# Down projection with int4 levels as stationary weights, scaled and summed at eviction

## The chip, the cores and the metric

The kernel runs on one core of a Trainium2 chip. The metric is the device time of one execution in microseconds. Beside the timed runs there is one profiled execution, whose trace gives the start, length and wait of each instruction on the five engines: TensorE (PE; its weight loads are PEld), VectorE (DVE), ScalarE (ACT), GpSimd (POOL) and SyncE (SP), which issues the DMAs.

## What is computed

The reference is one block of a model for 2 sequences of 512 tokens and 512 channels: a state-space mixer, then a feed-forward network (FFN), each between layer norms with a residual. The change touches the last product of the FFN only, and the norm behind it:

```
Wg, Wu, Wd = dequant(gate_q, gate_s), dequant(up_q, up_s), dequant(down_q, down_s)
h = silu(x @ Wg.T) * (x @ Wu.T)          # [2, 512, 1792]
y = h @ Wd.T                             # down projection, [2, 512, 512]
x2 = x2 + layernorm(y)
```

`dequant` takes levels from -8 to 7 and one scale for each output row and each group of 128 inputs: W[o, i] = q[o, i] * s[o, i // 128]. Everything is to be of float32 accuracy.

## The kernel before

TensorE multiplies in a reduced float32 format, so a float32 operand is split into a high and a low half (names ending in `_hi` and `_lo`), and a product of two split operands is three matmuls (`split_product`, L424 to L427): high by high, high by low, low by high. Integer levels from -8 to 7 are exact in the high half alone.

The work runs in one stream. Up to about 905 us come the mixer and its output; the FFN follows, and its order is written out by hand in one instruction list for each engine.

**Gate and up** (`hidden`, L608). The 1792 hidden channels make 14 tiles `i` of 128; a tile has 4 groups of 128 inputs. The levels are the stationary weights and the tokens the moving operand: channels lie on partitions, 1024 tokens along the free axis. As the scale belongs to the channel and the group of inputs, each group of four matmuls (two batches, high and low half of x) goes to a PSUM pair of two banks of its own, and at eviction it is scaled by a value per partition and summed in SBUF. For the gate and for up, ScalarE and VectorE share the evictions (`evict`, L834 on ScalarE and L1328 on VectorE, whose instruction is L1336); POOL adds, multiplies and makes the low half of h (`add_gate`, `product`, `low_half`). The result is `h_hi`, `h_lo` [channel, token].

**Down** (`down`, L630). Here h is the stationary operand, 128 tokens at a time, and the dequantized weights are the moving one: token tile `t` (8 of them) by 512 output channels, accumulated in bank `t` over all 14 hidden tiles. Each (i, t) is a `split_product`, so 14 x 8 x 3 = 336 matmuls. The eight banks hold the whole output, and nothing leaves PSUM in the stage. The weights are made for each `i`: SP loads the levels and the scales, the latter copied to all partitions (`load_down`, L399); VectorE multiplies (`dequant_down`, L1311); ScalarE rounds to the high half (`split_down`, L819, instruction L826); POOL subtracts for the low half (`split_down`, L996, instruction L999). The buffers hold four tiles of weights and two of levels. Between these, VectorE runs `finish_x2` (L1352) for each of the eight token tiles of the residual: a 128x1 product (L1355) and an addition in place over 128x512 (L1358).

**The end.** The tiles i = 12 and 13 are interleaved by token tile, so bank 0 is done first. For each token tile VectorE takes the moments from PSUM (`moments`, L1055: bn_stats, bn_aggr, plus EPS), POOL makes the reciprocal root (`power`, L893, instruction L896), VectorE a shift (L1370), ScalarE normalizes from PSUM into `f_g` (L884), and POOL (L1005) or VectorE (L1375), by turns, adds it to the residual `oacc`; SP stores.

Each engine works its list in order; a wait of one instruction holds all behind it on that engine.

Of the kernel before, what the change touches and what calls it, by code (L numbers as in the profile page):

```python
# [5 lines left out]
F32 = mybir.dt.float32  # L6
F32R = mybir.dt.float32r
# [54 lines left out]

def part_done(i):

    return max(p for p, (f, _) in enumerate(PARTS) if f == i) + 1
# [17 lines left out]
def mixer_and_ffn(nc, x, win, wdt, wo, parg, hpar, consts, gu_q, gu_s, dn_q, dn_s, out):  # L83
# [5 lines left out]
    with ExitStack() as ctx:  # L89
# [20 lines left out]
        sb("to_512_bytes", [P, 56], F32)  # L110
# [35 lines left out]
        f_s = sb("f_s", [P, 2 * DM], F32, ffn)  # L146
        f_hi = sb("f_hi", [P, 2, 2 * DM], F32R, ffn)
        f_lo = sb("f_lo", [P, 2, 2 * DM], F32R, ffn)
# [5 lines left out]
        h_lo = sb("h_lo", [P, FT, T], F32R, ffn)  # L154
        ffn.close()
# [37 lines left out]
        f_w, f_hi_done, f_lo_done = (sem(n) for n in ("f_w", "f_hi_done", "f_lo_done"))  # L193
# [102 lines left out]

        cumf = cumb[:].rearrange("p s h i -> p (s h i)")
# [17 lines left out]
        def _(sp):  # L315
# [50 lines left out]
            def body(g):  # L366
                for b, c, u, q, more, gn, bn in steps(g):
                    if c < NC - 2:
                        load_cum(g, b, c + 2, u, q + 2)
                        load_ecum(g, b, c + 2, u)  # L370
                    elif more:
                        load_cum(gn, bn, c + 2 - NC, u + 1, q + 2)
                        load_ecum(gn, bn, c + 2 - NC, u + 1)
                    st = b * NC + c
                    if not last_group(g):
                        for n in range(NTILE):
                            if SPLIT_AT[n] == st + 1:
                                load_w(g + 1, n)
                        if st == 0:
                            load_wo(g + 1)  # L380
                    elif st in (1, 2):
                        for t in (2 * st - 2, 2 * st - 1):
                            sp.wait_ge(ip_done, (NU - 1) * NTILE + t + 1)
                            load_x(t)
                    elif st == NC:
                        sp.wait_ge(ip_done, NU * NTILE)
                        sp.dma_start(f_sc[:], gu_s).then_inc(s_fsc, 16)
                        load_f(0)
# [34 lines left out]
        def _(pe):  # L423
# [206 lines left out]
            def down(i, t):  # L630
                tok = slice(t * P, (t + 1) * P)
                return split_product(bank[t][:], h_hi[:, i, tok], h_lo[:, i, tok], down_slot(f_hi, i),
                                     down_slot(f_lo, i), i == 0, i == FT - 1)

            def wait_down(i):
                pe.wait_ge(h_hi_done, max(part_done(i), part_done(1)))
                pe.wait_ge(h_lo_done, max(part_done(i), part_done(1)))
                pe.wait_ge(f_hi_done, i + 1)
                pe.wait_ge(f_lo_done, i + 1)

            for i in range(FT - 2):
                wait_down(i)
                for t in range(NT):
                    if i == 0 and t % 2 == 0:
                        wait_evicted(pe, NP - 1, 1, t // 2)
                    last = down(i, t)
                last.then_inc(dn_mm, 1)

            wait_down(FT - 2)
            wait_down(FT - 1)  # L650
            for t in range(NT):
                down(FT - 2, t)
                down(FT - 1, t).then_inc(dn_mm, 1)
# [3 lines left out]
        def _(act):  # L657
# [161 lines left out]
            def split_down(i):  # L819

                act.wait_ge(f_w, i + 1)
                if i > 3:
                    act.wait_ge(dn_mm, i - 3)
                else:
                    act.wait_ge(lv_mm, part_done(FT - 2 + i // 2) * NGRP)
                nc.scalar.activation(down_slot(f_hi, i), f_s[:, half(i)], ACT.Copy).then_inc(f_hi_done, 1)  # L826
# [5 lines left out]
            act.wait_ge(s_fsc, 16)  # L832
# [27 lines left out]
            for p in range(NP):  # L860
                if p > 0:
                    silu(p - 1)
                evict(p, 0, 0)
                if 2 < p < NP - 1:
                    copy_levels(p - 1)
                if p == NP - 1:
                    split_down(0)
                evict(p, 0, 2)
                if p < 2:
                    copy_x2(NC + 2 + p)  # L870
                evict(p, 1, 0)
                if p == NP - 1:
                    split_down(1)
                if p > 0:
                    high_half(p - 1)
            silu(NP - 1)
            high_half(NP - 1)
            for i in range(2, FT):
                split_down(i)

            for t in range(NT):
                act.wait_ge(shift_done, NT + t + 1)
                wait(act, y_out[t % 2], t // 2)
                nc.scalar.activation(f_g[:, t % 2, 0:DM], bank[t][:], ACT.Identity, scale=ln_rs[:, 3 * NT + t:3 * NT + t + 1],  # L884
                                     bias=ln_sh[:, NT + t:NT + t + 1]).then_inc(fin_n, 1)
# [3 lines left out]
        def _(pool):  # L889
# [106 lines left out]
            def split_down(i):  # L996

                pool.wait_ge(f_hi_done, i + 1)
                nc.gpsimd.tensor_tensor(down_slot(f_lo, i), f_s[:, half(i)], down_slot(f_hi, i).bitcast(F32), ALU.subtract  # L999
                                        ).then_inc(f_lo_done, 1)  # L1000

# [31 lines left out]
            for p in range(NP):  # L1033
                if p > 0:
                    product(p - 1)
                if p == NP - 1:
                    split_down(0)
# [3 lines left out]
            split_down(1)  # L1041
            product(NP - 1)
            low_half(NP - 1)
            for i in range(2, FT):
                split_down(i)
# [8 lines left out]
        def _(dve):  # L1054
# [256 lines left out]
            def dequant_down(i):  # L1311

                dve.wait_ge(s_down[i % 2], (i // 2 + 1) * 32)
                nc.vector.tensor_tensor(f_s[:, half(i)], f_q[:, half(i)], f_s[:, half(i)], ALU.mult).then_inc(f_w, 1)

# [10 lines left out]
            dve.wait_ge(s_fsc, 16)  # L1326
# [12 lines left out]
            for p in range(NP):  # L1339
                if p == NP - 1:  # L1340
                    dequant_down(0)
# [6 lines left out]
                if p == NP - 1:  # L1348
                    dequant_down(1)
# [10 lines left out]
            for i in range(2, FT):  # L1360
                dequant_down(i)
                if i <= NT + 1:
                    finish_x2(i - 2)


# [11 lines left out]
            for t in range(NT):  # L1377
                dve.wait_ge(dn_mm, FT - 2 + t + 1)
                moments(3 * NT + t, bank[t][:])
                if t > 0:  # L1380
                    shift(t - 1)
                if t > 2 and t % 2 == 1:
                    add_residual(t - 2)
            shift(NT - 1)
# [3 lines left out]
def lay_out(a):  # L1388
# [23 lines left out]
    def by_partition(v, n):  # L1412
# [23 lines left out]
        "dn_s": a["L0_ffn_down_s"].T,  # L1436
# [18 lines left out]
```

## Time and profile before

Three runs took 1091.43, 1093.06 and 1095.86 us; the median is 1093.06. The profiled execution took 1094.95 us, of which its span (from the first to the last instruction) is 1093.1.

| | us |
|---|---|
| profiled execution | 1094.95 |
| its span | 1093.1 |
| TensorE busy | 1047.6 |
| VectorE busy | 879.9 |
| POOL busy | 792.9 |
| ScalarE busy | 655.3 |
| first matmul of the down projection | 1004.36 |
| start of its last matmul | 1083.49 |

Busy shares are means over the whole span; the stages have different limits, so the rows below give single stretches. A time such as 1004.36 is counted in microseconds from the start of the span. A recorded matmul of 512 columns lasts about 0.39 us, but the next one starts sooner, as matmuls are pipelined: the step from start to start is what counts.

### The profile page before, as it was taken

What the parts mean: (1) busy time and instruction counts of PE and PEld (TensorE: products, weight loads), DVE (VectorE), ACT (ScalarE), POOL (GpSimd) and SP (SyncE); (2) the same over time, 40 slices, a digit from 0 to 9 for tenths busy, and PEclk for the clock granted to TensorE, in tenths of its full rate; (3) what the DMA queues carried; (4) which work ended last, traced back from release to release, by engine and by line L of the source; (5) the groups of instructions that cost most, each with busy time, mean ns of one, the idle gap of its engine ahead of it and who ended that gap; (6) DMA issues with size and microseconds to landing.
All of it is one profiled execution on the core that took longest, in us unless ns stands there. A gap on an engine that the chain in (4) does not pass through costs nothing.

```text
span 1093.1 us, 17563 instructions
## 1 busy us (share of the span) xinstructions
PE 1047.6 (96%) x5656; PEld 854.8 (78%) x5656; DVE 879.9 (80%) x1318; ACT 655.3 (60%) x1248; POOL 792.9 (73%) x680
## 2 busy tenths in 40 slices
PE   5899999999999999999999999999999869999996
PEld 3677888888888888888888888888887657777785
DVE  6778888888788888888797878888879998888615
ACT  3766665757576657666666666665755537886112
POOL 4267877787687868786967788678764957999433
PEclk9999999999999999999999999999999989999998
DMA  6132424333433334233324242423232411222422
GB/s 241 58 115 60 109 61 131 79 87 68 117 88 78 80 117 108 77 96 95 97 68 127 64 111 62 132 78 87 68 79 68 100 58 58 61 75 77 133 79 78
DMA packets 115946, 99.01 MB, mean 91 GB/s; under 512 B 5392, under 2 KB 95632, under 8 KB 114832
## 3 DMA queue, kind: packets, MB, share of 16 engines
q1 hardware_dynamic: 115856, 97.88, 31.8%
q8 instruction: 47, 0.77, 0.3%
q14 instruction: 43, 0.35, 0.1%
HBM read 95.24 MB, written 2.62 MB: 90 GB/s over the span
## 4 chain that ended last, share of the span: by engine, by line
PE 84%; DVE 7%; POOL 5%; issue 2%; ACT 1%; DMA 1%; SPq 0%; DVEq 0%; POOLq 0%; ACTq 0%
PE pair L425 19%; PE pair L427 19%; PE pair L426 19%; PE pair L541 5%; PE pair L616 4%; PE pair L549 4%; PE pair L617 4%; PE pair L558 4%; PE pair L525 2%; DVE acc L1091 2%; PE pair L521 1%; DVE ln_st L1058 1%; POOL ln_rs L896 1%; PE pair L496 1%; DVE xc L1112 1%
## 5 line engine op out<-in xcount | busy, mean ns | idle before, releaser
L425 PE MATMUL pair<-xT_hi,w_hi 128*128 128x512 f32 x640 | 256.2, 400 | 1.5 <-DVE gate L1102 1.5
L427 PE MATMUL pair<-xT_hi,w_lo 128*128 128x512 f32 x640 | 250.3, 391 | 0.0
L1091 DVE SCALAR_TENSOR_TENSOR acc<-pair,par,acc 128x511 f32<-128x511 f32 (+2 forms) x288 | 215.0, 747 | 43.8 <-ACT acc L693 37.0
L426 PE MATMUL pair<-xT_lo,w_hi 128*128 128x512 f32 x640 | 249.3, 390 | 0.0
L726 ACT ACTIVATE cumb<-cumb,tab 128x128 f32<-128x128 f32 x512 | 156.0, 391 | 0.4 <-DMA cumb<-cum_dram 0.4
L965 POOL TENSOR_TENSOR zbuf<-ybuf,gate 128x512 f32<-128x512 f32 x64 | 84.0, 1313 | 90.1 <-DVE ybuf L1250 90.1
L427 PEld LDWEIGHTS pair<-xT_hi,w_lo 128*128 128x128 f32 x640 | 120.3, 188 | 26.5
L425 PEld LDWEIGHTS pair<-xT_hi,w_hi 128*128 128x128 f32 x640 | 120.5, 188 | 25.0 <-issue 2.2
L426 PEld LDWEIGHTS pair<-xT_lo,w_hi 128*128 128x128 f32 x640 | 120.8, 189 | 23.5
L979 POOL TENSOR_TENSOR z_lo<-zbuf,z_hi 128x512 fp32r<-128x512 f32 x64 | 83.0, 1297 | 64.1 <-ACT z_hi L802 64.1
L704 ACT ACTIVATE th<-acc 128x512 f32<-128x512 f32 x96 | 59.9, 624 | 109.1 <-DVE acc L1091 107.3
L1112 DVE SCALAR_TENSOR_TENSOR xc<-th,acc 128x512 f32<-128x512 f32 x96 | 99.3, 1034 | 25.9 <-ACT th L704 15.5
L425 PE MATMUL pair<-wo_hi,z_hi 128*128 128x512 f32 x256 | 101.8, 398 | 1.7 <-DVE hst L1259 1.1
L693 ACT ACTIVATE acc<-pair,par 128x512 f32<-128x512 f32 x96 | 74.3, 775 | 47.5 <-PE pair L427 47.5
L1228 DVE TENSOR_TENSOR cumb<-cumb,smask 128x1024 f32<-128x1024 f32 x64 | 99.2, 1549 | 2.8 <-ACT cumb L732 2.8
L427 PE MATMUL pair<-wo_hi,z_lo 128*128 128x512 f32 x256 | 99.9, 390 | 0.0
L426 PE MATMUL pair<-wo_lo,z_hi 128*128 128x512 f32 x256 | 99.6, 389 | 0.0
L901 POOL TENSOR_TENSOR w_lo<-w_raw,w_hi 128x512 fp32r<-128x512 f32 x72 | 97.6, 1377 | 0.0
L616 PE MATMUL pair<-xT_hi,f_hi 128*128 128x512 f32 x224 | 90.5, 404 | 2.7 <-DVE f_g L1336 2.5
L617 PE MATMUL pair<-xT_lo,f_hi 128*128 128x512 f32 x224 | 88.4, 395 | 0.0
L698 ACT ACTIVATE th<-pair 128x512 f32<-128x512 f32 x64 | 38.0, 593 | 65.8 <-DVE xc L1112 33.1
L927 POOL TENSOR_TENSOR ybuf<-xc,par 128x512 f32<-128x512 f32 x64 | 76.8, 1201 | 0.0
(141 smaller groups left out, 2307.7 us busy)
## 6 DMA issues: line engine op xcount, KB each, us to landing
cumb<-cum_dram SPq DMA_DIRECT2D x64, 512.0 KB, 5.6
w_raw<-in_win SPq DMA_DIRECT2D x72, 256.0 KB, 2.9
ecum<-ecum_dram SPq DMA_DIRECT2D x96, 128.0 KB, 3.5
wo_raw<-in_wo SPq DMA_DIRECT2D x8, 1024.0 KB, 9.2
f_q<-in_gu_q SPq DMA_DIRECT2D x14, 512.0 KB, 3.5
f_q<-in_dn_q SPq DMA_DIRECT2D x14, 256.0 KB, 2.7
f_s<-in_dn_s SPq DMA_DIRECT2D x14, 256.0 KB, 3.6
oacc<-in_x SPq DMA_DIRECT2D x8, 256.0 KB, 5.8
```

The lines of the kernel that those rows point to most:

```text
L425: nc.tensor.matmul(o, l_hi, r_hi, start=first, stop=False)
L426: nc.tensor.matmul(o, l_hi, r_lo, start=False, stop=False)
L427: return nc.tensor.matmul(o, l_lo, r_hi, start=False, stop=final)
L616: nc.tensor.matmul(o, f_hi[:, i % 2, w], xT_hi[:, k, s], start=True, stop=False)
L617: last = nc.tensor.matmul(o, f_hi[:, i % 2, w], xT_lo[:, k, s], start=False, stop=True)
L726: last = nc.scalar.activation(cumb[:, c % 2, h, :], cumb[:, c % 2, h, :], ACT.Relu, scale=-1.0, bias=tab[:, u, CUM, c, h:h + 1])
L901: nc.gpsimd.tensor_tensor(w_lo[:, n, :, :].rearrange("p k c -> p (k c)"), src, w_hi[:, n, :, :].rearrange("p k c -> p (k c)").bitcast(F32) ...
L965: nc.gpsimd.tensor_tensor(zbuf[:], ybuf[:], gate[:, b, :, c * Q:(c + 1) * Q], ALU.mult).then_inc(z_done, 1)
L979: nc.gpsimd.tensor_tensor(z_lo[:], zbuf[:], z_hi[:].bitcast(F32), ALU.subtract).then_inc(z_lo_done, 1)
L1091: last = nc.vector.scalar_tensor_tensor(out=acc[:, k % 2, d:L], in0=bank[BANKS[n]][:, 0:L - d], scalar=par[:, u // NB, p0 + TAPS - 1 - d:p ...
L1112: nc.vector.scalar_tensor_tensor(out=xc[:, b, k, :], in0=th[:], scalar=1.0, in1=acc[:, k % 2, :], op0=ALU.add, op1=ALU.mult).then_inc(xc_d ...
L1228: nc.vector.tensor_tensor(cumb[:, c % 2, :, :], cumb[:, c % 2, :, :], smask[:].unsqueeze(1).broadcast_to([P, HG, Q]), ALU.mult).then_inc(m ...
```

## The change

In the down projection the operands change places. The levels are now the stationary weights, 128 inputs by 128 output channels, and h is the moving operand, 512 tokens of a batch at a time. Channels lie on partitions, so the scale of a group of inputs is one value per partition, and the low half of the weights is gone: each block of 128 channels `d` (4 of them) and tile `i` takes two matmuls per batch. A tile `i` is one group of inputs, so each (i, d) leaves PSUM pair `d` by itself and is scaled and added to the accumulator `d_acc` [channel, token] in SBUF. The list `DOWN` gives the order: tiles 0 to 11 with both batches (1024 tokens) in a block, then tiles 12 and 13 for batch 0, then for batch 1 (512 tokens).

At i = 0 ScalarE sets d = 0 and 2, VectorE d = 1 and 3. Later VectorE scales and adds in one instruction; but for the pairs in `DOWN_ADDED` (d = 3 always, and d = 2 in tiles 1, 4, 7, 10) ScalarE scales into one of two temporaries and POOL adds. When a batch is summed, TensorE transposes it back, 4 transposes for a token tile, into a bank each, and the norm goes on from there as before. The transposes of token tiles 0 and 1 stand ahead of the last four blocks, the others behind them. `finish_x2` stands behind VectorE's evictions of tiles 1 to 8. Broadcast scales, dequantizing and POOL's split go; ScalarE copies the levels (`copy_down`); all scales come in one early load to `d_sc`.

```diff
+DOWN = ([(i, d, tuple(range(NB))) for i in range(FT - 2) for d in range(KT)]
+        + [(i, d, (b,)) for b in range(NB) for i in (FT - 2, FT - 1) for d in range(KT)])
+DOWN_SET_BY_ACT = (0, 2)
+DOWN_ADDED = [(i, d) for i in range(1, FT) for d in range(KT) if d == KT - 1 or (d == KT - 2 and i % 3 == 1 and i < FT - 2)]
...
             def load_down(i):
-                wait(sp, f_lo_done, i - 1)
-                w = half(i)
-                if i == 0:
-                    sp.wait_ge(f_levels, FT)
-                sp.dma_start(f_q[:, w], dn_q[i]).then_inc(s_down[i % 2], 16)
-                sp.dma_start(f_s[:, w], dn_s[i].unsqueeze(0).broadcast_to([P, DM])).then_inc(s_down[i % 2], 16)
+                sp.wait_ge(f_levels, FT + max(i - 1, 0))
+                sp.dma_start(f_q[:, half(i)], dn_q[i]).then_inc(s_down[i % 2], 16)
...
+            def down(i, d, batches):
+                for n, b in enumerate(batches):
+                    o, s = down_bank(i, d, batches)[:, n * L:(n + 1) * L], slice(b * L, (b + 1) * L)
+                    w = down_slot(f_hi, i)[:, d * P:(d + 1) * P]
+                    nc.tensor.matmul(o, w, h_hi[:, i, s], start=True, stop=False)
+                    last = nc.tensor.matmul(o, w, h_lo[:, i, s], start=False, stop=True)
+                last.then_inc(dn_mm, 1)
...
+            for n, (i, d, batches) in enumerate(DOWN):
+                if d == 0:
+                    wait_down(i)
+                wait_down_bank(i, d, batches)
+                down(i, d, batches)
+                if (i, d, batches) == (FT - 2, KT - 1, (1,)):
+                    transpose_out(0)
+                    transpose_out(1)
+            for t in range(2, NT):
+                transpose_out(t)
...
+            for i, d, batches in DOWN:
+                if (i, d) == (0, KT - 1):
+                    high_half(NP - 1)
+                if d == 0 and batches[0] == 0 and 2 <= i + 2 < FT:
+                    copy_down(i + 2)
+                if evicted_by_act(i, d):
+                    evict_down(i, d, batches)
...
+            def add_down(i, d, batches):
+                n = down_count(i, d, batches, added_by_pool) - 1
+                wait_down_evicted(pool, i, d, batches)
+                wait_down_summed(pool, *sum_before(i, d, batches))
+                a = down_acc(d, batches)
+                nc.gpsimd.tensor_tensor(a, a, down_temp(n)[:, 0:len(batches) * L], ALU.add).then_inc(dn_pool, 1)
...
+            def evict_down(i, d, batches):
+                dve.wait_ge(dn_mm, DOWN.index((i, d, batches)) + 1)
+                a, src = down_acc(d, batches), down_bank(i, d, batches)
+                if i == 0:
...
+                    nc.vector.tensor_scalar(a, src, down_scale(i, d), None, ALU.mult).then_inc(dn_dve, 1)
+                else:
+                    wait_down_summed(dve, *sum_before(i, d, batches))
+                    nc.vector.scalar_tensor_tensor(out=a, in0=src, scalar=down_scale(i, d), in1=a,
+                                                   op0=ALU.mult, op1=ALU.add).then_inc(dn_dve, 1)
...
+            for i, d, batches in DOWN:
+                if by_dve(i, d):
+                    evict_down(i, d, batches)
+                if d == KT - 1 and 1 <= i <= NT and len(batches) == NB:
+                    finish_x2(i - 1)
+                if batches == (1,) and d == KT - 1:
+                    final_norm(i - (FT - 2))
+            for t in range(2, NT):
+                final_norm(t)
```

## Rows read from the trace of the kernel before

**Rows 1.** The page, busy time: us (share of the span) x instructions.

```profile
PE 1047.6 (96%) x5656; PEld 854.8 (78%) x5656; DVE 879.9 (80%) x1318; ACT 655.3 (60%) x1248; POOL 792.9 (73%) x680
```

**Rows 2.** The page, chain of waits: shares of the span by engine.

```profile
PE 84%; DVE 7%; POOL 5%; issue 2%; ACT 1%; DMA 1%; SPq 0%; DVEq 0%; POOLq 0%; ACTq 0%
```

**Rows 3.** Windows: us, busy (x instructions), granted clock, DMA share, GB/s.

```profile
940.00:985.00 45.00, 45.00 (x192) 35.31 (x192) 37.66 (x31) 36.18 (x36) 42.95 (x19) 1.00 0.22 71
1018.00:1083.00 65.00, 64.68 (x285) 53.61 (x286) 24.03 (x45) 9.14 (x14) 21.21 (x19) 1.00 0.28 90
...
896.00:901.00 5.00, 3.17 (x9) 2.40 (x10) 4.80 (x10) 2.40 (x3) 1.83 (x2) 0.75 0.00 0
1005.00:1020.00 15.00, 12.42 (x53) 9.57 (x53) 13.18 (x9) 4.15 (x5) 13.25 (x7) 1.00 0.24 79
```

**Rows 4.** Timeline of TensorE: start, us, engine, line, operation, tiles [idle <- releaser].

```profile
1004.36 0.39 PE L425 MATMUL pair<-f_hi,h_hi 128*128 128x512 f32 x1
...
1018.32 0.47 PE L425 MATMUL pair<-f_hi,h_hi 128*128 128x512 f32 x1 [1.91 <-POOL f_lo L999]
...
1083.49 0.39 PE L427 MATMUL pair<-f_hi,h_lo 128*128 128x512 f32 x1
```

**Rows 5.** Groups by line and form, 940 to 985: busy, mean ns | idle.

```profile
...
L1336 DVE SCALAR_TENSOR_TENSOR f_u<-pair,f_sc,f_u 128x1024 f32<-128x1024 f32 x18 | 23.1, 1284 | 6.5 <-ACT f_u L846 4.9
...
L1024 POOL TENSOR_TENSOR f_u<-f_u,f_th 128x1024 f32<-128x1024 f32 x7 | 16.9, 2419 | 1.1 <-DVE f_u L1336 0.5
...
L846 ACT ACTIVATE f_u<-pair,f_sc 128x1024 f32<-128x1024 f32 x6 | 6.7, 1118 | 3.3 <-PE pair L617 3.3
```

**Rows 6.** Line L1336, all of it: duration ns min/median/max, starts, forms.

```profile
L1336 DVE SCALAR_TENSOR_TENSOR f_u<-pair,f_sc,f_u x48: 742/1283/1289, 899.4 to 1007.0; 128x1024 f32<-128x1024 f32 x36, 128x512 f32<-128x512 f32 x12
```

**Rows 7.** Timeline of VectorE, around the start of the down projection.

```profile
1002.72 1.54 DVE L1314 TENSOR_TENSOR f_s<-f_q,f_s 128x512 f32<-128x512 int32 x1
1004.18 4.11 DVE L1336 SCALAR_TENSOR_TENSOR f_u<-pair,f_sc,f_u 128x1024 f32<-128x1024 f32 x3
...
1009.38 1.23 DVE L1355 SCALAR_TENSOR_TENSOR ln_sh<-ln_mv,ln_rs 128x1 f32<-128x1 f32 x1
1010.64 2.58 DVE L1358 TENSOR_SCALAR oacc<-oacc,ln_sh 128x512 f32<-128x512 f32 x1
...
1023.30 0.15 DVE L1355 SCALAR_TENSOR_TENSOR ln_sh<-ln_mv,ln_rs 128x1 f32<-128x1 f32 x1
1023.49 0.49 DVE L1358 TENSOR_SCALAR oacc<-oacc,ln_sh 128x512 f32<-128x512 f32 x1
```

**Rows 8.** Timeline of POOL in the same stretch.

```profile
1008.87 1.72 POOL L999 TENSOR_TENSOR f_lo<-f_s,f_hi 128x512 fp32r<-128x512 f32 x1
1010.55 2.39 POOL L1024 TENSOR_TENSOR f_u<-f_u,f_th 128x1024 f32<-128x1024 f32 x1
```

**Rows 9.** Timeline of ScalarE, last gate/up tile.

```profile
1001.82 1.12 ACT L846 ACTIVATE f_u<-pair,f_sc 128x1024 f32<-128x1024 f32 x1
```

**Rows 10.** Timeline of TensorE, two sets of four transposes in the mixer.

```profile
849.91 0.60 PE L525 MATMUL pair<-con,xc 128*128 128x128 f32 x4
850.35 0.60 PE L583 MATMUL pair<-con,xin 128*128 128x128 f32 x4
```

**Rows 11.** The tail: timeline of VectorE, and POOL's groups by form from 1018.

```profile
1074.40 0.70 DVE L1058 BATCH_NORM_STATS2 ln_st<-pair 128x6 f32<-128x512 f32 x1 [15.07 <-PE pair L427]
...
1077.12 0.70 DVE L1058 BATCH_NORM_STATS2 ln_st<-pair 128x6 f32<-128x512 f32 x1 [0.19 <-PE pair L427]
...
1090.00 0.69 DVE L1375 TENSOR_TENSOR oacc<-oacc,f_g 128x512 f32<-128x512 f32 x1 [0.84 <-ACT f_g L884]
...
L896 POOL TENSOR_TENSOR ln_rs<-ln_ve,mhalf 128x1 f32<-128x1 f32 x8 | 5.7, 714 | 14.0 <-DVE ln_ve L1064 14.0
...
L1005 POOL TENSOR_TENSOR oacc<-oacc,f_g 128x512 f32<-128x512 f32 x4 | 5.1, 1270 | 0.3 <-ACT f_g L884 0.3
```

More of the change, by code:

```diff
@@ L295, in wait_y, with down_scale, down_acc, down_bank @@
                 eng.wait_ge(y_done, u * (NC - 1) + c)
+        def down_scale(i, d):
+            return d_sc[:, d, i:i + 1]
+        def down_acc(d, batches):
+            acc_ = d_acc[:, d, :] if d < KT - 1 else xin[:, 0:2, :].rearrange("p a c -> p (a c)")
+            return acc_[:, batches[0] * L:(batches[-1] + 1) * L]
+        def down_bank(i, d, batches):
+            if len(batches) == NB:
+                return pair[d][:]
+            return bank[2 * d + (1 if (i, batches[0]) == (FT - 1, 0) else 0)]
+        def out_tile_bank(t):
+            return bank[2 * (t % NC) + (1 if t < NC else 0)]
+        def evicted_by_act(i, d):
+            return d in DOWN_SET_BY_ACT if i == 0 else (i, d) in DOWN_ADDED
+        def added_by_pool(i, d):
+            return i > 0 and (i, d) in DOWN_ADDED
+        def down_count(i, d, batches, kind):
+            upto = DOWN[:DOWN.index((i, d, batches)) + 1]
+            return sum(kind(*x[:2]) for x in upto)
+        def by_dve(i, d):
+            return not evicted_by_act(i, d)
+        def wait_down_evicted(eng, i, d, batches):
+            if evicted_by_act(i, d):
+                eng.wait_ge(dn_act, down_count(i, d, batches, evicted_by_act))
+            else:
+                eng.wait_ge(dn_dve, down_count(i, d, batches, by_dve))
+        def wait_down_summed(eng, i, d, batches):
+            if added_by_pool(i, d):
+                eng.wait_ge(dn_pool, down_count(i, d, batches, added_by_pool))
+            else:
+                wait_down_evicted(eng, i, d, batches)
+        def sum_before(i, d, batches):
+            return (i - 1, d, batches if i == FT - 1 else tuple(range(NB)))
+        def down_temp(n):
+            return (f_b, f_th)[n % 2]
         cumf = cumb[:].rearrange("p s h i -> p (s h i)")
@@ L637, in wait_down, with wait_down_bank, transpose_out @@
                 pe.wait_ge(h_lo_done, max(part_done(i), part_done(1)))
[L638 to L653, printed above, removed]
+                pe.wait_ge(f_levels, FT + i + 1)
+            def wait_down_bank(i, d, batches):
+                if i == 0:
+                    wait_evicted(pe, NP - 1, 1, d)
+                elif len(batches) == NB:
+                    wait_down_evicted(pe, i - 1, d, batches)
+                elif batches == (0,):
+                    wait_down_evicted(pe, FT - 3, d, tuple(range(NB)))
+                elif i == FT - 2:
+                    wait_down_evicted(pe, FT - 2, d, (0,))
+                else:
+                    wait_down_evicted(pe, FT - 2, d, (1,))
+            def transpose_out(t):
+                b = t // NC
+                wait_down_evicted(pe, FT - 1, t % NC, (b,))
+                for d in range(KT):
+                    wait_down_summed(pe, FT - 1, d, (b,))
+                    last = nc.tensor.transpose(out_tile_bank(t)[:, d * P:(d + 1) * P],
+                                               down_acc(d, (b,))[:, t % NC * P:(t % NC + 1) * P], ident)
+                last.then_inc(down_tp, 1)
+            for n, (i, d, batches) in enumerate(DOWN):
[8 more added lines that the diff above has]
+                transpose_out(t)
         @block.scalar
@@ L1375, in add_residual, with final_norm @@
                 nc.vector.tensor_tensor(oacc[:, t, :], oacc[:, t, :], f_g[:, 1, 0:DM], ALU.add).then_inc(y_out[1], 1)
[L1377 to L1379 removed]
+            def final_norm(t):
+                dve.wait_ge(down_tp, t + 1)
+                moments(3 * NT + t, out_tile_bank(t))
                 if t > 0:
@@ L1383, in _ @@
                     add_residual(t - 2)
+            for i, d, batches in DOWN:
+                if by_dve(i, d):
[6 more added lines that the diff above has]
+                final_norm(t)
             shift(NT - 1)
```

75 lines of the change are left out of this document (34 added, 41 removed).

## The prediction

> **What bounds the kernel now.** The page's busy shares come first: TensorE is busy 96% of the span, VectorE 80%, POOL 73% [rows 1], and the chain of waits gives TensorE 84% [rows 2]. That is a mean over stages, so the stretches were read next. In gate/up (940 to 985) TensorE is never idle, but POOL works 43 of 45 us and VectorE 38. In the down projection (1018 to 1083) TensorE is again never idle, while VectorE works 24 us of 65 and POOL 21 [rows 3]. So the down stage is bound by TensorE alone and the other engines have room: what the change spends. From 1018.32 to 1083.49 there are 287 steps from one matmul to the next, 0.227 us each; the stage begins at 1004.36 and has 336 matmuls, 76.3 us, and 2.6 us of waits for POOL's weight halves, the longer 1.91 [rows 4]. After its last matmul come 9.6 us of norm, residual and store.
>
> **TensorE.** The levels need no low half: 14 tiles x 4 blocks x 2 batches x 2 = 224 matmuls of 512 columns, 50.8 us, 25.4 less. The 2.6 us of waits go with the weight halves that caused them (the levels are loaded and copied about two tiles ahead). Four transposes of 128x128 stand from 849.91 to 850.35, where the next four begin [rows 10]: 0.44 a token tile; those of token tiles 0 and 1 lie inside the stage, 0.9. TensorE by itself would start its last matmul at 1083.5 - 25.4 - 2.6 + 0.9 = 1056.4.
>
> **VectorE's evictions.** Every block now leaves PSUM after each tile. Of the full blocks (128x1024, tiles 0 to 11) VectorE takes 2 in tile 0, 2 in each of tiles 1, 4, 7, 10 and 3 in each of the other seven: 31. Of the half blocks (tiles 12, 13, by batch) it takes 12. The same form in gate/up takes 1.284 us [rows 5], the half form 0.742 [rows 6]. Recorded ends overlap the next start by 0.08 (1002.72 + 1.54 against 1004.18 [rows 7]), so a step is 1.20 and 0.66. Together 37.2 + 7.9. I exclude a lower price, because rows of this form vary little. Eight finish_x2 pairs remain, 0.57 each when nothing holds them (0.15 and 0.49, at 1023.30 [rows 7]), 4.5. Sum 49.6: just under TensorE's 50.8. Dequantizing is gone (14 instructions).
>
> **What holds VectorE.** This term decides. At 1009.38 the first instruction of a pair, 128x1, took 1.23 us: it ended when POOL's instruction of 1008.87 + 1.72 ended. The second, at 1010.64, took 2.58: POOL had begun its next at 1010.55 and held it until 1012.94 [rows 7, 8]. So a pair waits for the rest of POOL's running instruction, and where POOL has another queued it slips in between the two and is waited for whole. The eviction itself is not held: 1283 ns at the median and 1289 at most, beside a POOL almost always busy [rows 3, 6].
> POOL now gets the adds of d = 3 in tiles 1 to 11 and of d = 2 in tiles 1, 4, 7, 10: 15 of 2.42 us [rows 5], and 4 halves. In tiles 1, 4 and 7 two adds stand queued and VectorE has only two evictions (2.4 us) ahead of its pair: the pair meets the first add (rest 0 to 2.4, I take 1.2) and then the whole second (2.4, less 0.2 of its own time): 3.4, three times 10.2. In tiles 2, 3, 5, 6, 8 there are three evictions (3.6 us) against one add: rest 0 to 1.5, I take 0.6 as most of the add is over by then: 3.0. Sum 13.2; bounds 0 (POOL idle at every pair) and 8 x (2.4 + 2.2) = 36.8. VectorE then needs 62.8 us and replaces TensorE as the bound: four PSUM pairs let TensorE run only one tile ahead of the evictions, so each held pair ends in TensorE's waits.
>
> **ScalarE and POOL.** ScalarE gets 17 full evictions of about 1.12 [rows 5] and 4 halves, some 22 us, beside the 14 copies of weights that it had before: far under 50.8, nothing. It would cost if POOL's two temporaries were late, but 15 adds are 36.3 us against some 55. SP loses 14 broadcasts of scales and gains one load ahead of the stage: nothing, its queue was waiting.
>
> **The clock times.** VectorE loses the second dequantization of the last gate/up tile (1002.72), so its last three evictions start when ScalarE's is done, 1001.82 + 1.12 + 0.09 = 1003.03 in place of 1004.18, and with 4.11 for the three end at 1007.15 [rows 7, 9]. TensorE starts the stage at 1004.36 as before; block 3 waits about 0.1 for a bank. From 1007.15: 37.2 (31 evictions) + 4.5 (pairs) + 13.2 (held) + 5.9 (9 half evictions) = 1067.95, and 0.5 of waiting where the halves begin: 1068.4. Now transposes 0 and 1, 1.0 with a hand-over, and the last 4 half blocks, 1.8: the last matmul starts near 1071.0, 12.5 sooner than now.
>
> **The tail.** Before, the last two tiles were interleaved by token tile, so the norm ran beside TensorE: the third bn_stats stood at 1077.12, 6.4 us ahead of the last matmul; from it to the end of the last add (1090.69) are 13.6 us, paced by VectorE and POOL in turn, and 2.4 more to the end [rows 11]. Now POOL's rstd of token tile 0 is queued behind its last add, and the third bn_stats behind that on VectorE: 0.4 to the eviction (bn_stats at 1074.40 stood that far behind its matmul), 0.7 (estimate: ScalarE's half eviction, from 1.12), 1.27 the half add, 0.55 to 0.71 rstd [rows 11], 0.4 shift and hand-overs: 3.4. Tail 3.4 + 13.6 + 2.4 = 19.4 in place of 9.6. It can be 1 or 2 shorter, since the first two tiles' statistics are done, or longer if POOL is behind.
>
> **Sum.** 1071.0 + 19.4 = 1090.4 against 1093.1: 2.7 us less. The profiled execution took 1094.95, so 1092.3 by its own time; the runs' median is 1.9 below it: 1090.5.
>
> **Rivals.**
> B, the pairs find POOL idle, and TensorE and VectorE end together: 13.2 less, 1077; with only the three double waits gone (6.6), 1084. For it: five of eight pairs have one add in their tile, and the pair of 1023.30 went free. Against: 36 us of adds in 55.
> C, slower: POOL holds most pairs twice over. At the bound of 36.8 the time is 1090.5 + 23.6 = 1114, with 3.4 for all eight 1104. It decides from a held sum of 15.8 upwards, by 0.5% from 21.3. For it: a waiting VectorE delays TensorE and so may line the pairs up with POOL's adds. Against: in five tiles nothing is queued behind the running add. The Trainium skill, Perfetto Trace Analysis, Optimizing Scalar/DVE Operations, speaks against such a split: VectorE and GpSimd share a read port, so moving work between the two "might not help". Taken for every eviction, 15 x 2.42 + 4 x 1.27 = 41 us would be added to VectorE's 49.6, and the stage would be longer than now, near 1119; the eviction's 1289 ns at most says that only the pairs are held, so that form has 0.02 of C's chance.
> D, the clock falls: between 896 and 901, after TensorE's waits at the start of gate/up, the granted clock was 0.75 [rows 3], part of it at 1.2 GHz, where a tile's 16 matmuls would take 7.3 us against VectorE's 5. One tile lost in each of three stalls, 3 x 2.3: 1097. Against: from 1005 to 1020, busy 12.4 of 15, the clock stayed 1.00.
>
> **How the numbers follow.** Forecast 0.50, B 0.30, C 0.16, D 0.04. A measurement tells 0.5% (5.5 us) from no change. The forecast's own range is 1084 to 1097 (held sum 7 to 19): a quarter of it is faster, a twentieth slower. Faster: 0.12 + 0.27 of B = 0.39; slower: 0.03 + 0.14 of C + 0.02 of D = 0.19; same 0.42. The range reaches to 1077 and to 1101 into B and C.
>
> **What would show it.** Right: 5,576 matmuls in place of 5,656 (112 fewer, 32 transposes more); TensorE's waits in the stage named for VectorE's accumulators, some 10 to 15 us; finish_x2's second instruction at about 2.6 us three times; last matmul near 1071; 19 us behind it. Wrong: TensorE without gaps (B); pairs of 3 us and more in most tiles (C); the clock below 1 in the stage (D); evictions above 1.3 us; a tail of 10 to 12.

## The result, and the profile after

The changed kernel takes 1089.03 us at the median of 14 runs (1085.33 to 1091.19); the kernel before, on the same chip, 1093.41 (14 runs, 1091.43 to 1095.86). The ratio is 0.9956, with a 95% interval of 0.9945 to 0.9967: 4.4 us less, clear of the scatter (the interval leaves out 1), but within the half per cent that the prediction calls no change, and 1.5 us under its 1090.5. The profiled execution took 1085.38 us, of which the span is 1083.6.

The page's busy line after, us (share of the span) x instructions; it answers [rows 1]:

```profile
PE 1028.7 (95%) x5576; PEld 835.3 (77%) x5576; DVE 910.6 (84%) x1347; ACT 674.8 (62%) x1269; POOL 813.4 (75%) x685
```

TensorE has the 80 instructions less that were counted on, and is busy 18.9 us less; VectorE is busy 30.7 us more. The page's chain of waits after, by engine, answers [rows 2]:

```profile
PE 83%; DVE 7%; POOL 6%; issue 2%; ACT 1%; DMA 0%; SPq 0%; DVEq 0%; POOLq 0%; ACTq 0%
```

Over the whole span almost nothing has moved, and the page alone can't tell what happened, so the stage is taken by itself. These are windows of the kernel after (us; busy and instructions of PE, PEld, DVE, ACT, POOL; granted clock; DMA share; GB/s): the whole down projection, 4 us of it, and the tail behind the last matmul.

```profile
1001.00:1064.30 63.30, 57.10 (x233) 42.61 (x232) 60.84 (x64) 28.69 (x35) 47.80 (x22) 0.97 0.15 46
1030.00:1034.00 4.00, 3.67 (x11) 2.67 (x12) 3.96 (x6) 0.00 (x0) 1.57 (x1) 0.73 0.18 66
1064.30:1083.60 19.30, 3.26 (x26) 2.67 (x24) 14.34 (x35) 6.90 (x9) 11.73 (x13) 0.72 0.29 109
```

VectorE works 60.84 of the stage's 63.3 us: it is the bound there, where TensorE was [rows 3]. The same stage and tail before:

```profile
1004.40:1083.50 79.10, 76.52 (x337) 62.67 (x335) 36.57 (x56) 14.19 (x20) 33.64 (x24) 1.00 0.27 88
1083.50:1093.10 9.60, 0.38 (x2) 0.00 (x0) 5.77 (x13) 3.11 (x4) 4.95 (x5) 0.64 0.42 158
```

From first to last matmul start, the stage went from 79.13 to 63.26 us (from the timelines' starts, [rows 4] and below). The tail went from 9.61 to 19.32. Stage and tail together give 6.2 us; the stage's 15.9 us are for the larger part given back by the tail.

TensorE's timeline after, at the stage's two ends and at its longest wait:

```profile
1001.02 0.39 PE L695 MATMUL pair<-h_hi,f_hi 128*128 128x512 f32 x1
...
1027.58 0.39 PE L696 MATMUL pair<-h_lo,f_hi 128*128 128x512 f32 x1
1030.33 0.47 PE L695 MATMUL pair<-h_hi,f_hi 128*128 128x512 f32 x1 [2.36 <-DVE d_acc L1465]
...
1032.09 0.63 PE L695 MATMUL pair<-h_hi,f_hi 128*128 128x512 f32 x1
1032.52 0.63 PE L696 MATMUL pair<-h_lo,f_hi 128*128 128x512 f32 x1
...
1064.28 0.40 PE L696 MATMUL pair<-h_lo,f_hi 128*128 128x512 f32 x1
```

Where VectorE's time went is in its timeline; `finish_x2` is now L1450 and L1453, the eviction L1465. Tiles 1, 4 and 7, for which the prediction put two additions on POOL:

```profile
1008.71 1.26 DVE L1450 SCALAR_TENSOR_TENSOR ln_sh<-ln_mv,ln_rs 128x1 f32<-128x1 f32 x1
1010.01 2.58 DVE L1453 TENSOR_SCALAR oacc<-oacc,ln_sh 128x512 f32<-128x512 f32 x1
...
1024.82 1.56 DVE L1450 SCALAR_TENSOR_TENSOR ln_sh<-ln_mv,ln_rs 128x1 f32<-128x1 f32 x1
1026.41 2.57 DVE L1453 TENSOR_SCALAR oacc<-oacc,ln_sh 128x512 f32<-128x512 f32 x1
...
1039.62 0.15 DVE L1450 SCALAR_TENSOR_TENSOR ln_sh<-ln_mv,ln_rs 128x1 f32<-128x1 f32 x1
1039.81 0.49 DVE L1453 TENSOR_SCALAR oacc<-oacc,ln_sh 128x512 f32<-128x512 f32 x1
```

And POOL's additions beside these three (L1145):

```profile
1007.56 2.40 POOL L1127 TENSOR_TENSOR h_lo<-f_u,h_hi 128x1024 fp32r<-128x1024 f32 x1 [1.17 <-ACT h_hi L940]
1009.92 2.39 POOL L1145 TENSOR_TENSOR d_acc<-d_acc,f_b 128x1024 f32<-128x1024 f32 x1
...
1023.96 2.40 POOL L1145 TENSOR_TENSOR d_acc<-d_acc,f_b 128x1024 f32<-128x1024 f32 x1 [1.98 <-ACT f_b L974]
1026.32 2.38 POOL L1145 TENSOR_TENSOR xin<-xin,f_th 128x1024 f32<-128x1024 f32 x1
...
1037.27 2.41 POOL L1145 TENSOR_TENSOR xin<-xin,f_th 128x1024 f32<-128x1024 f32 x1 [5.69 <-ACT f_th L974]
1040.02 2.55 POOL L1145 TENSOR_TENSOR d_acc<-d_acc,f_b 128x1024 f32<-128x1024 f32 x1 [0.34 <-ACT f_b L974]
```

In tiles 1 and 4 the first instruction of the pair ends with POOL's running one, and the second waits for the next one whole, as in [rows 7, 8]. In tile 7 the pair began as one addition ended (1037.27 + 2.41) and its second instruction, at 1039.81, before the next, at 1040.02: it was free, and this time POOL's addition was the longer one, 2.55 us against 2.38 to 2.41 in the other rows here. The eight 128x1 instructions lasted 1.26, 1.29, 0.60, 1.56, 0.15, 0.15, 0.15 and 0.74 us; the eight 128x512 ones 2.58, 0.49, 0.48, 2.57, then four of 0.48 or 0.49. Less their own 0.15 and 0.49 that is 8.9 us held.

VectorE's evictions and TensorE's waits in the stage, from the groups by form and from the list of waits (us in total, times, longest):

```profile
L1465 DVE SCALAR_TENSOR_TENSOR d_acc<-pair,d_sc,d_acc 128x1024 f32<-128x1024 f32 x29 | 35.4, 1276 | 1.1 <-PE pair L696 1.1
...
L1465 DVE SCALAR_TENSOR_TENSOR d_acc<-pair,d_sc,d_acc 128x512 f32<-128x512 f32 x12 | 8.1, 742 | 0.0
```

```profile
PEld pair L695 <- issue: 6.9, 5, 2.7
PE pair L695 <- DVE d_acc L1465: 5.1, 4, 2.4
PEld pair L695 <- DVE d_acc L1465: 3.9, 10, 0.6
```

The price of an eviction stood as taken (1.284 and 0.742), beside a POOL that worked 47.8 of 63 us. The Trainium skill, SBUF — State Buffer, Who interferes with whom, says in its own terms that a VectorE instruction with at most one SBUF input, outside its two-port modes, does not contend with GpSimd, and that one with two SBUF inputs contends with a GpSimd instruction that reads SBUF. The rows agree: the eviction reads one operand from PSUM and one from SBUF (beside its 128x1 scale) and stays at 1276 ns; the 128x1 product of two SBUF operands went from 146 ns up to 1556, beside POOL's additions, which read SBUF. The 128x512 tensor_scalar, which that section of the Trainium skill counts among those that can enter a two-port mode, went from 485 up to 2585; no row shows the mode itself.

### The profile page after: what moved, and what is told of

The parts are those of the page before. It is cut to its first block, busy times and chain, and to the rows that moved or that the text cites. A ratio compares the mean times of both kernels' runs of the same rounds, so it can differ in the third digit from the quotient of the medians.

```text
span 1083.6 us, 17554 instructions
## 1 busy us (share of the span) xinstructions
PE 1028.7 (95%) x5576; PEld 835.3 (77%) x5576; DVE 910.6 (84%) x1347; ACT 674.8 (62%) x1269; POOL 813.4 (75%) x685
## 4 chain that ended last, share of the span: by engine, by line
PE 83%; DVE 7%; POOL 6%; issue 2%; ACT 1%; DMA 0%; SPq 0%; DVEq 0%; POOLq 0%; ACTq 0%
PE pair L485 18%; PE pair L487 18%; PE pair L486 17%; PE pair L601 6%; PE pair L676 5%; PE pair L609 5%; PE pair L677 4%; PE pair L618 4%; PE pair L585 2%; DVE acc L1195 1%; PE pair L581 1%; DVE d_acc L1465 1%; POOL ln_rs L999 1%; DVE ln_st L1162 1%; PE pair L695 1%
## 5 line engine op out<-in xcount | busy, mean ns | idle before, releaser
L1216 DVE SCALAR_TENSOR_TENSOR xc<-th,acc 128x512 f32<-128x512 f32 x96 | 98.9, 1030 | 25.9 <-ACT th L787 15.5
L776 ACT ACTIVATE acc<-pair,par 128x512 f32<-128x512 f32 x96 | 74.3, 776 | 47.4 <-PE pair L487 47.4
```

Source lines behind the costliest of these rows:

```text
L1216: nc.vector.scalar_tensor_tensor(out=xc[:, b, k, :], in0=th[:], scalar=1.0, in1=acc[:, k % 2, :], op0=ALU.add, op1=ALU.mult).then_inc(xc_d ...
```

## The experiments

The theory from these rows: the stage is bound by VectorE, and what makes it longer than TensorE's own time is the eight `finish_x2` pairs, above all what POOL's additions hold of them. Rivals: TensorE is the bound in spite of its gaps; the evictions alone fill VectorE; the gain is no more than the matmuls left out, whatever the operands' order. All times below are beside the kernel before on the same chip; "stage" and "tail" are read from each trace as above.

| kernel | stage, us | tail, us | median, us | ratio to before, 95% |
|---|---|---|---|---|
| before | 79.13 | 9.61 | 1093.41 | |
| after | 63.26 | 19.32 | 1089.03 | 0.9956 [0.9945, 0.9967] |
| no_pairs | 53.44 | 19.27 | 1077.52 | 0.9857 [0.9840, 0.9875] |
| short_adds | 53.88 | 18.96 | 1077.15 | 0.9849 [0.9833, 0.9866] |
| pairs_on_act | 53.41 | 19.25 | 1077.92 | 0.9860 [0.9845, 0.9874] |
| before_two_products | 59.85 | 12.60 | 1076.09 | 0.9843 [0.9820, 0.9865] |
| one_shift | 61.21 | 19.27 | 1085.82 | 0.9937 [0.9921, 0.9954] |
| split_four | 54.03 | 17.53 | 1076.75 | 0.9859 [0.9844, 0.9874] |
| after_again | 63.27 | 19.31 | 1087.79 | 0.9957 [0.9941, 0.9973] |
| after_one_product | 64.49 | 19.37 | 1087.71 | 0.9959 [0.9938, 0.9981] |
| act_one_product | 51.01 | 19.55 | 1074.66 | 0.9835 [0.9806, 0.9863] |

**The pairs left out.** The residual is then without its shift; nothing else is left out.

```diff
-                if d == KT - 1 and 1 <= i <= NT and len(batches) == NB:
-                    finish_x2(i - 1)
...
-                act.wait_ge(shift_done, NT + t + 1)
+                act.wait_ge(shift_done, t + 1)
```

> The eight finish_x2 pairs are left out (the residual lacks its mean term, so the output differs). Theory, held pairs: VectorE bounds the down stage of the changed kernel because of the pairs, 4.5 us of their own work and about 9 of waiting for POOL; without them VectorE has 45 us against TensorE's 51.7, TensorE bounds the stage, and the time falls by 9 to 11 us against the changed kernel, with VectorE idle in the stage. Rival, work alone: the waits fill time that VectorE would have idled anyway; 4.5 us less at most. Rival, bank release: TensorE with the latency of each eviction bounds the stage; 0 to 1 us less.

Measured: the stage is 9.8 us shorter and the tail the same. The window of its stage:

```profile
1002.30:1055.70 53.40, 52.27 (x232) 42.50 (x231) 47.95 (x47) 28.79 (x35) 47.30 (x22) 1.00 0.20 55
```

TensorE is busy 52.27 of 53.4 us at full clock and VectorE 47.95, though POOL adds as much as in the kernel after. So neither the evictions nor the additions beside them are too much; the pairs are. They cost VectorE 8.9 us held and 5.1 of their own; 9.8 of the 14.0 come back, because TensorE is the bound again.

**POOL's additions made short.** The pairs stay, the additions are of one column (the rest of each sum is left out).

```diff
-                nc.gpsimd.tensor_tensor(a, a, down_temp(n)[:, 0:len(batches) * L], ALU.add).then_inc(dn_pool, 1)
+                nc.gpsimd.tensor_tensor(a[:, 0:1], a[:, 0:1], down_temp(n)[:, 0:1], ALU.add).then_inc(dn_pool, 1)
```

> POOL's adds to the accumulators take one column only (the sums lack these parts, so the output differs); the pairs stay on VectorE, and every wait stays. Theory, held pairs: POOL is idle at nearly every pair, the 9 us of holding go, VectorE needs about 50 us and TensorE 51.7; with 1 us of the tail (POOL's last add) 8 to 10 us less than the changed kernel, finish_x2's two instructions near 0.15 and 0.49 us. Rival, work alone, and rival, bank release: about 1 us less, from the tail.

Measured: 53.88. The pairs of this kernel, by line (ns minimum/median/maximum, first and last start):

```profile
L1450 DVE SCALAR_TENSOR_TENSOR ln_sh<-ln_mv,ln_rs x8: 147/150/1277, 1010.8 to 1038.7; 128x1 f32<-128x1 f32 x8
...
L1453 DVE TENSOR_SCALAR oacc<-oacc,ln_sh x8: 485/488/503, 1012.2 to 1038.9; 128x512 f32<-128x512 f32 x8
```

The same pairs, in the same places of VectorE's list, now cost what they cost alone (but one, which met POOL's low half of h, left as it was). With the run before, this shows the cause: not the pairs' own work, but POOL's 128x1024 additions holding them.

**The pairs on ScalarE.** All the computation is kept: one early VectorE instruction makes the eight shifts, and ScalarE adds them behind its evictions of tiles 1 to 8.

```diff
+                if p == 1:
+                    nc.vector.scalar_tensor_tensor(out=ln_sh[:, 0:NT], in0=ln_mv[:, NT:3 * NT:2, 0], scalar=-1.0,
+                                                   in1=ln_rs[:, NT:3 * NT:2], op0=ALU.mult, op1=ALU.mult).then_inc(shift_done, 1)
...
+                nc.scalar.activation(oacc[:, t, :], oacc[:, t, :], ACT.Identity, bias=ln_sh[:, t:t + 1]).then_inc(x2_done, 1)
```

> The eight shifts are made in one VectorE instruction during gate/up, and ScalarE adds them (128x512, 0.6 us each) behind its evictions of tiles 1 to 8; all of the computation is kept. Theory, held pairs: ScalarE has some 30 us free in the stage, so this is worth nearly all that leaving the pairs out is: 9 to 11 us less than the changed kernel, about 1079. Rival, work alone: 4.5 less. Rival, bank release: 0 to 1 less.

Measured: 1077.92 us, 1.4% under the kernel before and about 11 under the kernel after. ScalarE's additions, from the groups by form:

```profile
L979 ACT ACTIVATE oacc<-oacc,ln_sh 128x512 f32<-128x512 f32 x8 | 5.7, 712 | 0.0
```

0.712 us each, 0.717 at most, beside a POOL that is busy 47.4 of the stage's 53.4 us: none of the eight is held. This version beats both kernels.

In these three runs stage and tail together are 9.7 to 9.9 us shorter than in the kernel after, as the theory has it. The medians fell by more, 11.5, 11.9 and 11.1 us, which is above all three ranges expected; the 1 to 2 us over lie in neither the stage nor the tail, and are not explained.

**The kernel before with two products.** It leaves out the product of the high half of h with the low half of the weights, which makes it less exact; the order of the operands stays.

```diff
-                return split_product(bank[t][:], h_hi[:, i, tok], h_lo[:, i, tok], down_slot(f_hi, i),
-                                     down_slot(f_lo, i), i == 0, i == FT - 1)
+                nc.tensor.matmul(bank[t][:], h_hi[:, i, tok], down_slot(f_hi, i), start=i == 0, stop=False)
+                return nc.tensor.matmul(bank[t][:], h_lo[:, i, tok], down_slot(f_hi, i), start=False, stop=i == FT - 1)
```

> The kernel before, with the matmul of the high half of h by the low half of the weights left out of the down projection (the weights' low half is still made, but not used; the output is less exact). It tells what TensorE's 112 matmuls were worth by themselves. Theory: the stage before was bound by TensorE alone, so 112 x 0.227 = 25.4 us go, less what the making of the weights then holds: 20 to 25 us less than before, about 1070. Rival: the chain that makes the weights (scales' load, VectorE, ScalarE, POOL) paces the stage soon after; 12 us less or fewer.

Measured: 112 matmuls less give 19.3 us of stage, not 25.4, the tail grows by 3.0, and the time falls by 17 where more than 20 were expected: that number missed. The reason is in the waits, the longest of them, and two windows:

```profile
PE pair L632 <- POOL f_lo L999: 5.6, 3, 3.6
...
1016.65 0.76 PE L632 MATMUL pair<-f_hi,h_hi 128*128 128x512 f32 x1 [3.64 <-POOL f_lo L999]
```

```profile
1010.00:1020.00 10.00, 6.36 (x22) 4.83 (x21) 6.99 (x4) 2.21 (x3) 6.56 (x4) 0.83 0.36 109
1020.00:1030.00 10.00, 10.00 (x45) 8.26 (x44) 6.20 (x10) 1.90 (x3) 3.27 (x3) 1.00 0.47 154
```

The low half is not used any more, but this version still makes it and waits for it, and all three waits are for it. For the longest one, ScalarE had finished the tile's high half at 1012.92, as TensorE ran out of work (1013.01); POOL finished its low half at 1016.50. The clock is low behind that wait, and from 1020 to 1050 TensorE is busy throughout. So much of the missing 6 us belongs to the experiment, and it does not show that the making of the weights would pace a stage of two products. For the change it says that the matmuls left out are worth at least 19 us of stage even in the old layout, by this run; what the new layout has over this is the accuracy, and what it pays for it is VectorE's time and the longer tail.

**One shift for all, additions left on VectorE.** The eight 128x1 products become one early instruction; the eight 128x512 additions stay in their places.

```diff
                 k = NT + 2 * t
-                nc.vector.scalar_tensor_tensor(out=ln_sh[:, t:t + 1], in0=ln_mv[:, k, 0:1], scalar=-1.0, in1=ln_rs[:, k:k + 1],
-                                               op0=ALU.mult, op1=ALU.mult).then_inc(shift_done, 1)
-                dve.wait_ge(shift_done, t + 1)
+                dve.wait_ge(shift_done, 1)
```

> All eight 128x1 products of finish_x2 are made in one VectorE instruction during gate/up; the eight 128x512 additions stay on VectorE where they were. Theory, POOL slips in between the two instructions of a pair: each addition now waits for the rest of one add at most, so the double waits (4.2 us in the profiled run of the changed kernel) and the 128x1 work (1.2) go, a rest of some 4 to 5 us stays: 4 to 6 us less than the changed kernel, about 1084, and no addition longer than 2.4 us. Rival, POOL's whole queue is ahead of VectorE whatever the order: the additions still wait for two adds, 1 us less only.

Measured: the stage is only 2.05 us shorter, and the 4 to 6 us expected did not come (3.2 by the medians, 2.1 by the ratios). The rival falls too, as no addition waits for two of POOL's. The theory had 4 to 5 us of held time left; there are 8.6, from the timeline of its additions:

```profile
1011.11 1.53 DVE L1453 TENSOR_SCALAR oacc<-oacc,ln_sh 128x512 f32<-128x512 f32 x1
...
1029.77 2.22 DVE L1453 TENSOR_SCALAR oacc<-oacc,ln_sh 128x512 f32<-128x512 f32 x1
...
1035.49 0.47 DVE L1453 TENSOR_SCALAR oacc<-oacc,ln_sh 128x512 f32<-128x512 f32 x1
...
1038.27 2.48 DVE L1453 TENSOR_SCALAR oacc<-oacc,ln_sh 128x512 f32<-128x512 f32 x1
```

The double waits are gone, as they must be with one instruction, but seven of the eight additions now meet a running one of POOL (1.53, 1.34, 1.57, 1.34, 2.22, 2.48 and 1.56 us), where in the kernel after four pairs were held singly or doubly early on and three went free in a row. My sum kept the old meetings and took the seconds out of them; the meetings themselves moved. What stays of the theory is the cause; its arithmetic of single meetings does not carry over to another order.

**The last four tiles by batch.** On top of pairs_on_act, tiles 10 to 13 go batch by batch, and the transposes, norms and roots of token tiles 0 to 2 are set among the last blocks.

```diff
+I0 = FT - 4
+DOWN = ([(i, d, tuple(range(NB))) for i in range(I0) for d in range(KT)]
+        + [(i, d, (b,)) for b in range(NB) for i in range(I0, FT) for d in range(KT)])
```

> pairs_on_act, with the last four tiles (not two) done for batch 0 and then for batch 1, and the norms of token tiles 0 to 2 placed between the evictions of batch 1 on each engine. Theory: the tail of 19 us is long because the norms, paced by VectorE and POOL at 1.67 us a token tile, stand behind the last matmul; three norms moved ahead take about 5 us out of the tail, but VectorE's evictions of batch 1 then wait for them, so the last matmul comes 2 to 4 us later: 1 to 3 us less than pairs_on_act, about 1076. Rival: the tail is set by the transposes and POOL's last add, which stay; no change, or 1 to 2 us more.

Measured: the tail is 1.7 us shorter, the stage 0.6 longer, and the ratios 0.9859 and 0.9860 are not told apart: the 1 to 3 us expected did not come. The tail is the pace of the six norms that stand behind the last matmul, some 1.7 us from one to the next, so 1.7 us is about one norm moved, where three were meant to be.

**The kernel after once more.** Nothing is changed; the question was whether the 6 us spread of its runs is the meetings falling out differently.

> The changed kernel once more, for a second trace: its times lie from 1085.3 to 1091.2 us, and the profiled run was one of the shortest. Theory: which pairs meet two queued adds depends on phase, so a longer run has more held time (9 us in the first trace, up to the predicted 13 or more) with the same tail of 19 us. Rival: the spread comes from ahead of the down projection, and the first down matmul starts later by as much as the run is longer.

Measured: the eight pairs last the same to within 0.03 us, the stage is 63.27 and the tail 19.31. The held time is the same in both traces, so it does not make the difference between them, and the theory that it varies has nothing for it. What moved is where the stage began: 1003.42 in place of 1001.02, 2.4 us, and the two profiled times differ by 2.4 (1087.79 and 1085.38). Between these two traces the whole difference comes from ahead of the down projection; for the other runs, which have no trace, that is not shown.

**One product, after and pairs_on_act.** The product with the low half of h is left out, so TensorE has half the matmuls of the stage.

```diff
-                    nc.tensor.matmul(o, w, h_hi[:, i, s], start=True, stop=False)
-                    last = nc.tensor.matmul(o, w, h_lo[:, i, s], start=False, stop=True)
+                    last = nc.tensor.matmul(o, w, h_hi[:, i, s], start=True, stop=True)
```

> The changed kernel with the matmuls of the low half of h left out of the down projection, so 112 matmuls of 512 columns in place of 224, 25.4 us less for TensorE; every eviction stays (the output is less exact). Theory, VectorE bounds the stage: 49.6 us of work and its held pairs stay, so from the first to the last down matmul there are still 59 to 64 us (63.3 now), and the time falls by 4 us at most. Rival, TensorE bounds the stage with short waits between: the stage falls by 15 us or more.

> The same cut made in pairs_on_act, where I take TensorE to bound the stage of 53.4 us (50.8 of matmuls). Theory: the stage falls until VectorE's 31 full and 12 half evictions bound it, 45 us and some 3 at its ends: 47 to 49 us, the time 4 to 6 us less than pairs_on_act. Rival, the stage of pairs_on_act is bound by VectorE already: no change, 53 us.

Measured: with 112 matmuls fewer the kernel after is no faster in the stage, 64.49 against 63.26, just above the 59 to 64 expected; VectorE is busy 62.96 us of it. That rules out TensorE as its bound. Its waits, and a window over the second kernel's stage and 2 us of its tail:

```profile
PE pair L695 <- DVE d_acc L1464: 16.7, 18, 3.6
```

```profile
1002.00:1055.00 53.00, 39.91 (x129) 22.45 (x128) 49.52 (x50) 34.51 (x43) 47.38 (x23) 0.91 0.19 55
```

With the pairs on ScalarE the stage goes from 53.41 to 51.01 us, not to the 47 to 49 expected, and the median falls by 3.3 us (2.7 by the ratios), not by 4 to 6. So TensorE is the bound of pairs_on_act, but by 2.4 us only: behind it stands VectorE, busy 47.5 of these 51.0 us, and the wait of the transposes for POOL's last sum has grown from 1.0 to 2.3 us. Little is left to win in that stage without taking work from more than one engine.

The pairs of after_one_product tell something more, in tiles 6 and 7 (`finish_x2` is L1449 and L1452 there):

```profile
1037.32 1.66 DVE L1449 SCALAR_TENSOR_TENSOR ln_sh<-ln_mv,ln_rs 128x1 f32<-128x1 f32 x1
...
1041.80 0.48 DVE L1449 SCALAR_TENSOR_TENSOR ln_sh<-ln_mv,ln_rs 128x1 f32<-128x1 f32 x1
1042.32 2.55 DVE L1452 TENSOR_SCALAR oacc<-oacc,ln_sh 128x512 f32<-128x512 f32 x1
```

Both pairs went free in the kernel after. Here the first is held and the second is held over a whole addition, so there are three such pairs, and the held time is 12.1 us in place of 8.9.

## Why the prediction came out as it did

**TensorE alone, right.** 5,576 matmuls, as forecast. Without the pairs the stage is 53.44 us; the prediction's 1056.4 for the last matmul, from a start at 1004.36, makes 52.0, 1.4 less; 1.0 of it is a wait of the transposes inside the stage for POOL's addition, where 0.1 was taken.

**The evictions, right.** 1276 and 742 ns; they were not held. That removes the slower rival's strong form, in which POOL's 41 us would have been added to VectorE. The rule weighed there, that moving work between these two engines "might not help" (the Trainium skill, Perfetto Trace Analysis, Optimizing Scalar/DVE Operations), held here only for the instructions whose operands all lie in SBUF.

**The held sum, mis-sized: 13.2 us against 8.9.** This was the term that decides, and its mechanism, POOL's additions holding the pairs, was right, as short_adds shows. The doubles of tiles 1 and 4 cost 3.2 and 3.5 us where 3.4 was taken. The five singles cost 1.1, 0.45, 0, 0 and 0.6, together 2.2 against 3.0. The failed step is the third double, in tile 7: it took POOL as equally busy in tiles 1, 4 and 7. The double of tile 4 made VectorE late, so that the pair of tile 5 came when its tile's addition was over. TensorE waited 2.36 us and then stepped 0.427 us from matmul to matmul; so tile 6's blocks came late, ScalarE waited 6.43 us for one, and POOL, which waits for ScalarE, idled for 5.69 before 1037.27:

```profile
1036.07 1.12 ACT L974 ACTIVATE f_th<-pair,d_sc 128x1024 f32<-128x1024 f32 x1 [6.43 <-PE pair L696]
```

POOL's addition of tile 6 began behind that tile's pair (1036.64) and ended with the start of tile 7's. One double wait was thus followed by three free pairs, in both traces of this kernel. The run after_one_product bears the account out: it has the same double in tile 4 (1.53 and 2.54 us) and a free pair in tile 5. But with half the matmuls TensorE is less late, POOL's addition of tile 6 began at 1036.59, ahead of that tile's pair at 1037.32, and the third double came. Its held sum of 12.1 us is near the 13.2. As the whole stage is changed there, this is support and no proof: no run took the wait in tile 4 away alone. The sum treated the eight pairs as independent of one another; [rows 7, 8] could not have shown that, but the four PSUM pairs, which the prediction itself names as the link from VectorE to TensorE, could.

**TensorE's waits, missed.** "Some 10 to 15 us" of waits named for VectorE's accumulators were 5.1, in four waits. Another 3.9 us stand as waits of its weight loads for the same accumulators and 6.9 as time with no releaser shown. The held time is there, but a smaller part of it bears the name I said to look for.

**The last matmul, near for two reasons.** 1071.0 was forecast and 1064.28 came. Of the 6.7 us, 3.3 are the stage starting at 1001.02 in place of 1004.36, which the change does not explain: the first matmul of gate/up, ahead of all that was changed on TensorE, is already 3.5 us earlier (887.30 against 890.75), and after_again starts its stage 2.4 later. The other 3.4 are the stage itself: 66.6 forecast, 63.26 measured, where the held sum was 4.3 too large and the other terms 0.9 too small.

**The tail, right: 19.4 against 19.3.** Its pieces are right as well: the third bn_stats stands 3.07 us behind the last matmul (3.4 forecast), and from it to the end of the last addition (1080.45, 0.69) are 13.8 us against 13.6. The rows, from VectorE's timeline after, answer [rows 11]:

```profile
1067.35 0.69 DVE L1162 BATCH_NORM_STATS2 ln_st<-pair 128x6 f32<-128x512 f32 x1
...
1080.45 0.69 DVE L1477 TENSOR_TENSOR oacc<-oacc,f_g 128x512 f32<-128x512 f32 x1 [0.84 <-ACT f_g L987]
```

**The rivals.** B, all pairs free, did not happen here, but its time did when it was brought about: 1077 forecast, 1077.15 and 1077.92 measured with the additions short and with the pairs moved. C did not come: no tile but 1 and 4 had a double. Its argument, that a waiting VectorE delays TensorE and so lines the pairs up with POOL's additions, went the other way in tiles 6 and 7. D came in one place, behind the 2.36 us wait (clock 0.73 from 1030 to 1034), where three were priced; the sign named for it, a clock below 1 in the stage, did show (0.97). Its own cost is not separable here, since in the same stretch VectorE, not TensorE, was the bound.

**The median, in part by luck.** The 1.5 us between 1090.5 and 1089.03 hide larger misses that offset each other: stage and tail gave 6.2 us where the sum had 2.7, and some of it did not reach the median. (The sum's last step is also out by 0.1: 1092.3 less 1.9 is 1090.4.)

**What stays open.** From a start at 1004.36 the measured stage and tail end at 1086.9, 6.2 us ahead of the span before, where the sum had 2.7; both traces of the kernel after show it. The medians differ by 4.4 (interval 3.6 to 6.0, from the ratio). By these figures about 1.8 us lie ahead of the stage, in the part that the two kernels nearly share. Stage starts ranged from 1001.0 to 1004.0 over the traces of kernels built on the change, and the two traces in the old layout, which share the code ahead of it, start at 1004.36 and 1002.75. From the first matmul of gate/up to the start of the stage are 113.6 to 114.7 us in all of them, so most of the range arises ahead of gate/up. No run here was made to tell a change of that part from its scatter.

## What to carry to other kernels

A saving on the bound engine is worth what the next engine in that stage leaves: here TensorE lost 25 us of work, VectorE's evictions took up almost all of the room, and eight small instructions on top of them decided the stage. When VectorE becomes the bound beside a busy POOL, look for its instructions whose operands all lie in SBUF, and move those first, to ScalarE if it has room; the evictions from PSUM can stay. And count what an interleaving before hid: the norm tail doubled because the output of all tiles now comes at the end.

## What the runs showed of the hardware that I had not expected

Removing one instruction of a held pair did not halve the held time: with the doubles gone it went from 8.9 to 8.6 us, as the remaining additions fell on other phases of POOL's work (seven of eight held, up to 2.48 us against 0.47 alone). After one 2.36 us wait, in which the granted clock still read 1.00 from 1028 to 1030, TensorE ran at 0.427 us a step, the lower of its two levels (1.2 GHz), from 1032.09 to 1035.08, though it had already been working again since 1030.33; the 1.59 us wait before 1013.94 left the clock at 1.00 from 1014 to 1018. And with half the matmuls, in after_one_product, the mean clock of the whole stage was 0.84, and the stage was only 1.2 us longer, with 3.3 us more of held time on VectorE: TensorE, with half the matmuls, had the time.
